# A graph convolution kernel whose turn of the means and dense product move two batches forward in each step of layer 1

## The chip, the cores and the metric

The kernel runs on one core of a Trainium2 chip. The metric is the device time of one execution in microseconds (us). Three timed runs of the kernel before gave 2252.92, 2254.87 and 2254.50 us, a median of 2254.5 us.

## The reference, cut to what matters

6250 nodes carry 256 features each, and 206,250 edges (both directions of 100,000 drawn ones and a loop for each node) are sorted by destination. Two graph convolutions and a mixture of eight experts follow one another:

```python
def _sage_conv(x, src, dst, W_l, b_l, W_r):
    gathered = jnp.take(x, src, axis=0)
    summed = jax.ops.segment_sum(gathered, dst, num_segments=N_NODES)
    deg = jax.ops.segment_sum(jnp.ones_like(dst, dtype=x.dtype), dst, num_segments=N_NODES)
    mean_nb = summed / jnp.maximum(deg, 1.0)[:, None]
    return mean_nb @ W_l + b_l + x @ W_r

h = jax.nn.relu(_sage_conv(layernorm(x), src, dst, W1_l, b1, W1_r))      # layer 1
x = x + _sage_conv(h, src, dst, W2_l, b2, W2_r)                          # layer 2
# then x = x + experts(layernorm(x)): a gate picks 2 of 8 experts per node, each
# gelu(xf @ W1[e] + b1[e]) @ W2[e] + b2[e], weighted by a softmax over the two
```

## The kernel before, in words

The nodes are cut into 49 tiles of 128 (NT). Instead of gathering rows edge by edge, the kernel builds for each tile of destinations a block of counts, 128 sources by 128 destinations, for each of the 49 tiles of sources. VectorE (DVE) makes 0/1 matrices from the edges' keys, TensorE (PE) multiplies them into counts in PSUM, and ScalarE (ACT) copies the counts to SBUF. A tile's sums are then 49 blocks times the node table, each value held as a high and a low float16, so two products to a block. Layer 1 builds and uses the blocks; it also stores them to HBM (adj_d), and layer 2 loads them again.

Layer 1 is a loop of steps, one for each tile t. Step t sums tile t, builds the blocks of tile t+1 and finishes tile t-1. A step has 16 batches (BPT), numbered j from 0, and four engines run the same list of batches, each with its own code in a function step1 and its own insertions:

- PE, step1 (from line 1075): at each j the product of counts for batch j of tile t+1 (function count, four products at line 1029), then three blocks of sums, six products (function sums, lines 1039 and 1041; four blocks at the last j). Behind the sums of batch j == T_AT it turns tile t-1: eight products with the identity matrix bring its means and its own rows into the layout that a product needs (function turn, lines 1050 and 1054). Behind batch j == D_AT it takes the dense product of tile t-1, twelve products with the weights (function dense, line 1068). That makes 64 + 98 + 8 + 12 = 182 products to a step. A count waits until the 0/1 matrices are there (s_oh) and until the eviction before the last one is done (s_evac, two PSUM banks), a turn for the means (s_mean), a dense product for ScalarE's copies (s_tc). At its start a step waits for all 16 evictions of its own tile.
- ScalarE, step1 (from line 881): at each j the eviction of batch j (function evac, line 877). At T_AT it copies the turned tiles out of PSUM (function t_copy, lines 869 and 871). In the 16 steps from t = 2 to 17 it also squares and sums two chunks of expert weights (SQUARE_AT, line 816). In the 16 steps from t = 20 to 35 it prepares two chunks for a split into high and low halves: a scaling in place (scale_w, at SCALE_AT = 1 and 8, line 899) and a rounding to float16 (high_w, at HIGH_AT, line 906). scale_w waits for the chunk's load, high_w for the store that last used its buffer.
- DVE, step1 (from line 1488): it makes 0/1 matrices for two batches at a time, two instructions at line 1455, at most 8 batches ahead of PE (the ring). Behind the pair of batches 2 and 3 it computes the degree and the means of tile t-1 (lines 1466 to 1474), and behind the pair 12 and 13 (H_AT) the relu of tile t-1 (lines 1481 to 1486), which waits for the dense product. All of it is one queue: matrices behind a waiting relu wait too. A step begins with a copy of the keys (line 1446).
- GpSimd (POOL): in the 16 steps with high_w it subtracts the high half from the chunk (function split_w, line 675), stores both halves (line 678, split_d) and starts the load of the chunk two further on (line 669) into the buffer that it has just freed.
- SyncE (SP) stores each finished tile of blocks when its last eviction is done (line 499, 1568 KB) and, from t = 2 on, fills part of the experts' row buffer with zeros behind it (line 494, 1280 KB to xs_d). In the steps with squares it also loads the chunks to be squared.

Layer 2 and the experts' part have their own code and constants, which the change leaves alone; only their loads of layer 1's results follow layer 1.

Of the kernel before, what the change touches and what calls it, by code (L numbers as in the profile page):

```python
# [71 lines left out]
NX = NT // QT  # L72
EARLY = 3

T_AT, D_AT, M_AT, H_AT = 6, 9, 3, 12
R2_AT, T2_AT, D2_AT, X2_AT, G2_AT = 3, 8, 16, 35, 44
LOW_AT = (0, 3, 4, 6)
NORM_AT = (0, 3, 4)
# [3 lines left out]
ONE = D  # L82
LO = (D + 8, D)
Q_DVE = 4
SCALE_AT, HIGH_AT = (1, 8), (4, 11)
SQUARE_AT = (9, 13)
XT_AT, Y_AT, YW_AT = 4, 3, 5
WE = 4 * 2048
NW = 4 * NE
# [20 lines left out]
def build(nc, x, edges, W1l, b1, W1r, W2l, b2, W2r, Wg, bg, E1, eb1, E2, eb2, out):  # L110
# [10 lines left out]
    with ExitStack() as ctx:  # L121
# [644 lines left out]
        def _(act):  # L766
# [46 lines left out]
            def square_one(e, k, i):  # L813

                act.wait_ge(s_wraw[i], 32 * e + 16 * k + 16)
                act.activation(wraw[i], wraw[i], ACT.Square, accum_out=ss[:, bass.ds(4 * e + 2 * k + i + 7, 1)]
                               ).then_inc(s_wraw_used, 1)
# [63 lines left out]
            def step1(t, slot, build=True, post=True, expert=None, half=0, first=False, squares=None):  # L881

                for j in range(BPT):
# [6 lines left out]
                    if expert is not None and j in HIGH_AT:  # L890
                        high_w(expert, 2 * half + HIGH_AT.index(j), first and not half)
                    if squares is not None and j in SQUARE_AT:
                        square_one(squares, half, SQUARE_AT.index(j))

# [6 lines left out]
            def high_w(e, w, first=False):  # L901

                if not first:
                    act.wait_ge(s_whl_out[w % 2], 32 * e + 16 * (w // 2))
                act.wait_ge(s_scaled, 4 * e + w + 1)
                act.activation(w_hl[w % 2][:, 0:1024], w_in[w % 2], ACT.Copy).then_inc(s_high, 1)  # L906
# [909 lines left out]
```

## Time and profile before

| | |
|---|---|
| median of three timed runs | 2254.5 us |
| the profiled execution's own time | 2253.21 us |
| its span | 2251.7 us |
| mean granted clock of TensorE | 0.988 |
| PE busy | 2055.7 us (91%) |
| DVE busy | 1482.2 us (66%) |
| ACT busy | 1113.2 us (49%) |
| POOL busy | 573.3 us (25%) |
| dense products of layer 1 within a step | first at 155.03 us, last at 920.74 us |

The span is the time from the first to the last instruction of the profiled execution, and 1.5 us of its time lie around it. A busy share is an average over the whole execution. What follows reads layer 1 alone, in which a step is told from the next by the start of its dense product. Times of rows are microseconds from the span's start; the second number of a timeline row is how long it lasted, and a bracket tells how long the engine had been idle and what ended that.

### The profile page before, as it was taken

The numbers are of one execution on the slowest core, as the hardware profiler recorded it, in microseconds if no ns is written. First come the engines' busy times: TensorE is split into PE (matmuls) and PEld (weight loads), VectorE is DVE, ScalarE is ACT, GpSimd is POOL, SyncE is SP. The second block draws the span as 40 slices with busy tenths as digits, with TensorE's granted clock in tenths as the row PEclk, the third lists the DMA queues.
The fourth block names the chain that finished last, engine by engine and source line by source line (L and its number), as shares of the span: only waits on it lengthen the run. The fifth ranks groups of instructions, "written<-read, shape, count | busy, mean of one in ns | idle before, by whom it ended". The sixth has DMA issues, their size and how long they took to land. (4 is left out here: it accounts for less than half of the span.)

```text
span 2251.7 us, 64268 instructions
## 1 busy us (share of the span) xinstructions
PE 2055.7 (91%) x21169; PEld 1809.5 (80%) x21170; DVE 1482.2 (66%) x4192; ACT 1113.2 (49%) x2040; POOL 573.3 (25%) x475
## 2 busy tenths in 40 slices
PE   0189999989999999999999999999499999999996
PEld 0068888878888888888888888888399999999996
DVE  4886776678778777344444444444477777777775
ACT  5756666567777555233333333333244444444442
POOL 3600000035554000032222332222222222222222
PEclk9999999999999999999999999999799999999998
DMA  8326766468888454275545545454533333333332
GB/s 190 117 102 221 265 237 249 170 240 301 304 295 299 175 207 163 104 231 156 154 153 164 167 155 156 152 154 149 203 62 49 49 47 47 51 47 48 49 48 33
DMA packets 178546, 346.91 MB, mean 154 GB/s; under 512 B 39277, under 2 KB 150253, under 8 KB 165189
## 3 DMA queue, kind: packets, MB, share of 16 engines
q1 hardware_dynamic: 135637, 262.20, 35.4%
q0 software_dynamic: 35088, 67.25, 13.0%
q10 hardware_dynamic: 7776, 16.91, 2.0%
q8 instruction: 22, 0.36, 0.1%
q14 instruction: 23, 0.19, 0.0%
HBM read 164.28 MB, written 182.03 MB: 154 GB/s over the span
## 5 line engine op out<-in xcount | busy, mean ns | idle before, releaser
L1041 PE MATMUL bank<-arena 128*128 128x256 f16 x4802 | 1107.0, 273 | 0.0
L1039 PE MATMUL bank<-arena 128*128 128x257 f16 (+1 forms) x4802 | 1106.9, 273 | 0.0
L1039 PEld LDWEIGHTS bank<-arena 128*128 128x128 f16 x4802 | 469.6, 98 | 46.9
L1041 PEld LDWEIGHTS bank<-arena 128*128 128x128 f16 x4802 | 468.5, 98 | 44.8
L877 ACT ACTIVATE arena<-bank 128x392 f16<-128x392 f32 x784 | 376.6, 498 | 247.2 <-PE bank L1029 243.1
L997 ACT ACTIVATE work<-bank,eb1T,cc 128x256 f32<-128x256 f32 x448 | 252.8, 564 | 329.1 <-PE bank L1255 328.3
L1255 PE MATMUL bank<-work,arena 128*128 128x256 f16 x2688 | 367.4, 273 | 2.6 <-ACT work L989 2.6
L1271 PE MATMUL bank<-arena,work 128*128 x2688 | 366.2, 273 | 0.4 <-DVE work L1759 0.4
L1029 PE MATMUL bank<-onehots 128*128 128x98 f16 x3136 | 273.0, 210 | 37.4 <-DVE onehots L1455 29.0
L1455 DVE TENSOR_TENSOR onehots<-iota,keyt 128x1024 f16<-128x1024 f16 x392 | 291.8, 744 | 10.4 <-PE bank L1029 3.7
L754 POOL DMA_INDIRECT out_nodes<-work,ml x112 | 174.5, 1558 | 461.4 <-DVE work L1744 433.2
L1271 PEld LDWEIGHTS bank<-arena,work 128*128 128x128 f16 x2688 | 262.9, 98 | 31.1 <-issue 0.7
L1255 PEld LDWEIGHTS bank<-work,arena 128*128 x2688 | 261.3, 98 | 32.7 <-issue 2.9
L1029 PEld LDWEIGHTS bank<-onehots 128*128 128x128 f16 x3136 | 215.5, 99 | 81.8 <-issue 40.3
L711 POOL DMA_INDIRECT xs_d<-onehots,posi x98 | 98.6, 1006 | 653.2 <-DVE msum L1647 638.2
L1756 DVE TENSOR_SCALAR work<-work,scl 128x256 f16<-128x256 f32 x448 | 171.6, 383 | 115.2 <-ACT work L997 108.3
L1759 DVE SCALAR_TENSOR_TENSOR work<-work,scl 128x256 f16<-128x256 f32 x448 | 216.8, 484 | 15.9
L1455 DVE TENSOR_TENSOR onehots<-iotak,keyt 128x784 f16<-128x784 f16 x392 | 226.0, 577 | 0.0
L675 POOL TENSOR_TENSOR work<-work 128x1024 f16<-128x1024 f32 x32 | 98.1, 3066 | 148.8 <-ACT work L906 102.9
L1481 DVE SCALAR_TENSOR_TENSOR tmp<-bank,cc,biasb 128x256 f32<-128x256 f32 x49 | 23.7, 484 | 169.1 <-PE bank L1068 169.1
L1598 DVE SCALAR_TENSOR_TENSOR tmp<-bank,cc,biasb 128x256 f32<-128x256 f32 x49 | 23.7, 484 | 137.0 <-PE bank L1068 74.9
L869 ACT ACTIVATE mT<-bank 128x512 f16<-128x512 f32 x98 | 58.5, 597 | 105.2 <-PE bank L1054 105.2
(198 smaller groups left out, 1921.5 us busy)
## 6 DMA issues: line engine op xcount, KB each, us to landing
adj_d<-arena SPq DMA_DIRECT2D x47, 1568.0 KB, 5.5
arena<-adj_d SPq DMA_DIRECT2D x47, 1568.0 KB, 6.5
xs_d<-work SPq DMA_DIRECT2D x42, 1280.0 KB, 11.2
arena<-in_L_ffn_W SPq DMA_DIRECT2D x32, 512.0 KB, 4.8
work<-in_L_ffn_W POOLq DMA_DIRECT2D x32, 512.0 KB, 8.4
split_d<-work POOLq DMA_DIRECT2D x32, 512.0 KB, 7.0
work<-xs_d SPq DMA_DIRECT2D x56, 256.0 KB, 2.7
arena<-split_d ACTq DMA_DIRECT2D x5, 2048.0 KB, 13.3
```

What stands on the lines that cost most here:

```text
L711: pool.indirect_dma_start(xs_d, where, x2[slot], None).then_inc(s_scat[slot], 16)
L754: pool.indirect_dma_start(out, bass.IndirectOffsetOnAxis(ap=ml[slot][:, h, 0:1], axis=0), yt[slot][:, h, :], None, compute_op=ALU.add).the ...
L877: act.activation(view.rearrange("p a (s n) -> p a s n", n=GRP), cps[j % 2][:, 0:SUB * KW].rearrange("p (s a n) -> p a s n", s=SUB, n=GRP), ...
L997: act.activation(gel[c % 2], hps[c % 4][:, 0:FT], ACT.Gelu, bias=eb1T[:, bass.ds(e, 1), c], scale=cc[:, 3:4]).then_inc(s_gel, 1)
L1029: last = pe.matmul(cps[j % 2][:, g * KW:(g + 1) * KW], oh1[:, j % RING, g, :], oh2[:, j % RING, g, :], start=True, stop=True)
L1039: pe.matmul(into[:, 0:width], block, table[:, a, 0:width], start=(a == 0), stop=False, skip_group_check=True)
L1041: last = pe.matmul(into[:, 0:D], block, table[:, a, LO[layer]:LO[layer] + D], start=False, stop=(a == NT - 1), skip_group_check=True)
L1255: last = pe.matmul(hps[c % 4][:, 0:FT], w[wa], xT[slot][:, 2 * rb + k, :], start=(n == 0), stop=(n == 5))
L1271: last = pe.matmul(yps[slot][:, h, :], ghl[c % 4][:, ga, h * P:(h + 1) * P], w, start=(c == 0 and h == 0 and (ga, wb) == (0, 0)), stop=(c ...
L1455: last = dve.tensor_tensor(oh[:, j % RING:j % RING + WIDE, :, :].rearrange("p r s (n a) -> p (r s) n a", a=2), ids[:, :].rearrange("p (s n ...
L1756: dve.tensor_scalar(ghl[c % 4][:, 0, :], gel[c % 2], scl[:, S_G:S_G + 1], None, ALU.mult).then_inc(s_gh, 1)
L1759: dve.scalar_tensor_tensor(out=ghl[c % 4][:, 1, :], in0=gel[c % 2], scalar=scl[:, S_G:S_G + 1], in1=ghl[c % 4][:, 0, :], op0=ALU.mult, op1 ...
```

## The change

Three lines of constants change. T_AT is the batch behind which the means are turned and copied, D_AT the batch behind which the dense product is taken. M_AT (means) and H_AT (relu) stay. HIGH_AT is where ScalarE rounds an expert chunk, SQUARE_AT where it squares one.

```diff
-T_AT, D_AT, M_AT, H_AT = 6, 9, 3, 12
+T_AT, D_AT, M_AT, H_AT = 4, 7, 3, 12
...
-SCALE_AT, HIGH_AT = (1, 8), (4, 11)
-SQUARE_AT = (9, 13)
+SCALE_AT, HIGH_AT = (1, 8), (6, 12)
+SQUARE_AT = (8, 12)
```

T_AT is read by PE and ScalarE, D_AT by PE alone, the other two by ScalarE alone. At equal j ScalarE's order is eviction, copies, scaling, rounding, square. No instruction is added or removed.

## Rows read from the trace of the kernel before

**Rows 1.** The page's costliest groups: busy and mean, idle before, releaser

```profile
L1029 PE MATMUL bank<-onehots 128*128 128x98 f16 x3136 | 273.0, 210 | 37.4 <-DVE onehots L1455 29.0
```

**Rows 2.** Three stretches of layer 1: length, then busy (x instructions), PEclk, DMA share, GB/s

```profile
155.03:407.30 252.27, 251.11 (x2915) 222.67 (x2913) 182.52 (x384) 169.04 (x350) 0.00 (x0) 1.00 0.66 237
485.78:735.16 249.38, 237.46 (x2732) 207.55 (x2730) 196.16 (x360) 180.12 (x329) 127.12 (x87) 1.00 0.84 296
735.16:907.16 172.00, 171.94 (x2004) 153.05 (x2002) 125.49 (x264) 97.10 (x199) 0.00 (x0) 1.00 0.47 172
```

**Rows 3.** Timeline of all engines, one step of the stretch with POOL's work

```profile
565.27 4.15 POOL L675 TENSOR_TENSOR work<-work 128x1024 f16<-128x1024 f32 x1 [4.95 <-ACT work L906]
...
568.27 1.15 ACT L899 ACTIVATE work<-work,scl 128x1024 f32<-128x1024 f32 x1
...
568.80 0.82 PE L1068 MATMUL bank<-wsplit,mT 128*128 128x256 f16 x6
...
570.31 0.48 DVE L1481 SCALAR_TENSOR_TENSOR tmp<-bank,cc,biasb 128x256 f32<-128x256 f32 x1 [2.88 <-PE bank L1068]
...
570.96 0.29 DVE L1485 TENSOR_SCALAR arena<-tmp 128x256 f32 x1 [0.16 <-DVE tmp L1481]
...
571.74 0.68 DVE L1455 TENSOR_TENSOR onehots<-iota,keyt 128x1024 f16<-128x1024 f16 x1
...
572.95 2.14 POOL L675 TENSOR_TENSOR work<-work 128x1024 f16<-128x1024 f32 x1 [1.41 <-ACT work L906]
573.25 2.39 DVE L1455 TENSOR_TENSOR onehots<-iota,keyt 128x1024 f16<-128x1024 f16 x1
...
574.30 0.34 PE L1029 MATMUL bank<-onehots 128*128 128x98 f16 x4
...
575.47 0.36 SPq L499 DMA_DIRECT2D adj_d<-arena  x1
...
576.25 0.35 PE L1029 MATMUL bank<-onehots 128*128 128x98 f16 x4 [0.73 <-DVE onehots L1455]
```

**Rows 4.** Timelines of ACT, DVE and PE, the next step up to its batch 4

```profile
577.87 1.14 ACT L899 ACTIVATE work<-work,scl 128x1024 f32<-128x1024 f32 x1
...
579.11 0.56 DVE L1455 TENSOR_TENSOR onehots<-iotak,keyt 128x784 f16<-128x784 f16 x1
...
579.73 0.35 PE L1029 MATMUL bank<-onehots 128*128 128x98 f16 x4
```

**Rows 5.** DMA issues at 570.72, 576.38 and 708.86: KB, us to landing

```profile
work<-in_L_ffn_W POOLq DMA_DIRECT2D x1, 512.0 KB, 5.0
...
xs_d<-work SPq DMA_DIRECT2D x1, 1280.0 KB, 11.9
...
work<-in_L_ffn_W POOLq DMA_DIRECT2D x1, 512.0 KB, 8.8
...
work<-in_L_ffn_W POOLq DMA_DIRECT2D x1, 512.0 KB, 9.1
```

**Rows 6.** Timeline of SP: the store of blocks near the last of these

```profile
708.27 0.35 SPq L499 DMA_DIRECT2D adj_d<-arena  x1
```

**Rows 7.** Timelines of ACT and PE, end of a step of the stretch with squares

```profile
380.31 1.05 ACT L816 ACTIVATE arena<-arena 128x1024 f32<-128x1024 f32 x1
...
381.21 0.34 PE L1029 MATMUL bank<-onehots 128*128 128x98 f16 x4
...
382.60 0.35 PE L1029 MATMUL bank<-onehots 128*128 128x98 f16 x4 [0.17 <-DVE onehots L1455]
```

**Rows 8.** Timelines of POOL and ACT: its first sum in layer 1, then the first split

```profile
116.05 3.56 POOL L641 TENSOR_TENSOR arena<-arena 128x1792 f16<-128x1792 f32 x1 [7.12 <-issue]
...
454.96 1.05 ACT L906 ACTIVATE work<-work 128x1024 f16<-128x1024 f32 x1
...
463.69 2.20 POOL L675 TENSOR_TENSOR work<-work 128x1024 f16<-128x1024 f32 x1 [45.98 <-issue]
...
476.33 1.15 ACT L899 ACTIVATE work<-work,scl 128x1024 f32<-128x1024 f32 x1 [7.13 <-DMA work<-in_L_ffn_W]
```

## The prediction, made before the changed kernel was run

> **What bounds the kernel now.** I read the page's groups first, then busy time by stretch, then one step's timeline, then DMA issues. In the groups, PE is the busiest engine, and its counts have the only idle time of note behind them: 37.4 us before line 1029, 29.0 of it ended by DVE's matrices [rows 1]. The change touches layer 1's steps alone, so I cut layer 1 at dense products [rows 2]. A step has 182 products on PE, so 2915, 2732 and 2004 are 16, 15 and 11 steps. A step lasts 252.27 / 16 = 15.77 us with squares on ScalarE, 249.38 / 15 = 16.63 us with GpSimd's splits, and 172.00 / 11 = 15.64 us with neither. In the last PE is busy for 171.94 of 172.00 us: that is PE's own pace. The clock is full (1.00) in all three. So 15 x 0.99 = 14.9 us are lost in the middle stretch and 16 x 0.13 = 2.1 us in the first, and the rest of layer 1 has nothing to give except two pauses between the stretches. Layer 2 and the experts run their own code; they start earlier or later by what layer 1 gives.
>
> In a step of the middle stretch [rows 3] the dense product starts at 568.80 (call it D). DVE, idle for 2.88 us, begins the relu at 570.31 and is back at matrices at 571.74, D + 2.94. It makes those of batches 14 and 15 and copies the next keys; there GpSimd's subtraction slips in at 572.95, and DVE's next matrix instruction lasts 2.39 us instead of 0.68. PE's last count of the step is at 574.30, its next at 576.25, after 0.73 us of waiting for that instruction's pair. Undisturbed this takes about 1.1 us: 0.18 for four products of counts and eight sums at 0.109 (the step's other batches take 0.84), plus the loop. So 0.85 us of the 0.99 is lost here. The rest is at batch 4: DVE is late behind it, its pair ends at 579.11 + 0.56 = 579.67, and the count starts at 579.73 where 576.25 + 4 x 0.84 = 579.61 was due [rows 3, 4].
>
> **The change part by part.** *Turn and dense product.* The same 8 and 12 products are issued two batches earlier, and three batches still lie between them: no busy time is added or removed on PE. The turn waits for the means. DVE makes the matrices of batches 4 and 5 behind the means in its one queue, and PE needs them for the count ahead of this turn, so the means are always there: 0. The copies stand behind eviction 4 as they stood behind 6, and the delay that they give the second-next count stays: 0. The relu's place on DVE stays, but what it waits for comes 1.68 us earlier (2 x 0.84). In the plain stretch DVE only idles less: 0.
>
> In the middle stretch this is the gain. I write c0 for the first count of the next step; undisturbed, c0 = D + 8.35 (1.31 for the dense product, seven batches at 0.84, 1.16 for the last). Before, DVE made the first matrices at D + 4.45 (573.25), and PE wanted them at D + 1.31 + 5 x 0.84 + 1.1 = D + 6.6. Now PE wants them at D + 8.35. A block of 2.4 us in this place is covered.
>
> *Rounding at 6 and 12.* These set when GpSimd works. The one at 6 stands two evictions behind the turn's copies, where the scaling at 8 stood (568.27 [rows 3]); it runs from D - 0.5 to D + 0.5. GpSimd starts about 0.2 later, D + 0.7, when DVE has nothing to do, and ends at D + 2.9 (2.14 to 2.24 us). DVE's relu then starts at D + 1.51 and its second instruction at D + 2.16 (570.96): if blocked as the matrices were, until D + 2.9, DVE is 0.7 late, and its matrices for the next step end at D + 7.3 instead of 6.6. Cover is 1 us and more: 0. The one at 12: the rounding at 11 let GpSimd start at 572.95, 2.0 behind count 11, so now it asks at D + 1.31 + 3.36 + 2.0 = D + 6.7, that is c0 - 1.7. DVE may still have 0.6 us of matrices to make. If GpSimd waits for these, as at 565.27 [rows 3] (4.15 us instead of 2.14, while DVE's ran undisturbed), DVE loses nothing. If it gets in between, DVE ends at about c0 + 1.1, and the means, which could begin at c0, begin then. Before, the pair for batch 0 was done just ahead of c0 and the next pair, 1.1 us, behind it, and count 4 was 0.12 late; so now it waits about 0.25 us. Bounds per step: 0 and 0.25. I take 0.1.
>
> The Trainium skill (SBUF — State Buffer, Who interferes with whom) says that DVE with two SBUF inputs and GpSimd take one shared port pair for a whole instruction, in order of issue. The block of 2.39 us agrees. The 4.15 us does not: four of DVE's instructions passed first. By the rule the 0.25 would be paid in every step, 15 x 0.15 = 2.3 us less gain than by my 0.1.
>
> *The loads behind GpSimd.* GpSimd's second split of a step ends at c0 + 0.5 and its load is issued 1.3 later (before 575.09, 576.38), at c0 + 1.8 instead of c0 + 0.1. ScalarE wants that chunk at its scaling at 8 of the next step. Batch 8 is now behind the dense product: c0 + 8.61 (8 x 0.84, turn 0.44, dense 1.31, copies' delay 0.14), and ScalarE gets there 0.78 later (577.87 is 0.78 behind count 1 [rows 4]): c0 + 9.4. About 0.1 more is slack, since the count that an eviction behind it releases is due 2.5 us behind count 8. The load's landing: issued at 576.38, 0.91 us behind SP's store at 575.47, it took 8.8 us: store + 9.7 [rows 3, 5]. Issued at 708.86, 0.59 behind the store at 708.27, it took 9.1: again store + 9.7 [rows 5, 6]. So the queue that SP's store and fill make sets the landing, not the load's own issue; without it a load took 5.0 us [rows 5]. SP's store comes 1.17 behind the last count, which is at c0. Two loads with lags of 0.6 and 0.9 say nothing sure of one with 1.8: from landing unchanged (c0 + 9.7, a wait of 0.2 beyond the slack) to late by the whole shift of 0.9 (c0 + 10.6, a wait of 1.1). I take 0.3, near the rows. Before, the same wait was hidden by the dense product; that cover is gone. A wait at count 4 shifts batch 8 and eats the wait here, so I count 0.3 for both: 15 x (0.99 - 0.3) = 10.3 us gained. The first chunk's load is issued at D + 4.2, lands 5.0 later at D + 9.2, and its scaling is due at c0 + 1.6 = D + 10.0: 0.
>
> *Squares at 8 and 12.* The second square (1.05 us) ran behind eviction 13, and the step's last evictions came late: 381.21 to 382.60 is 1.39 us between the last count and the next step's first [rows 7], against the 1.1 to 1.2 undisturbed. One batch earlier ScalarE has caught up. The first square, now behind the dense product, occupies ScalarE no longer than the scaling of 1.14 us, which at batch 1 delays no count. 16 x 0.13 = 2.1 us gained, at worst 0. The pause that follows it ends with the step's last eviction: 0.2 gained.
>
> *The start of the splits.* The first rounding (454.96 to 456.0) came 7.7 us before GpSimd's split at 463.69, idle by "issue"; before its first sum GpSimd had idled 7.12 us in the same way [rows 8]. I read it as a fixed start-up. The rounding moves 2.4 us later (two batches, turn and copies ahead of it), the split to 466.1 and the load behind it from 467.4 to 469.8. ScalarE waited 7.13 us for that load, until 476.33, and PE with it. The load then landed 9.8 us behind the store; now it is issued 3.3 us behind it, so it lands 0 to 2.4 us later. I take 0.6 lost.
>
> **Sum.** 10.3 + 2.1 + 0.2 - 0.6 = 12.0 us. From the profiled execution's own 2253.2 that gives 2241.2; the median of the timed runs is 1.3 us above that execution, so 2242.5 is the forecast. Its own range is 2237 (no wait left in the middle stretch: 14.9 + 2.1 + 0.2) to 2249 (0.7 a step left: 15 x 0.29 = 4.4, + 2.1 + 0.2 - 1.2 = 5.5).
>
> **The rivals.** *The wait changes hands.* The chunk lands at store + 10.6, by the full shift. Each step then waits 1.1 us at batch 8 instead of 0.99 at its boundary: 15 x -0.1 + 2.3 - 1.2 = -0.4, 2255. For it: DMA is 0.84 busy in this stretch [rows 2]. Against: two lags, one landing. A milder form with 0.85 lost gives 15 x 0.14 + 2.3 - 0.6 = 3.8, 2251. *Slower.* GpSimd's second subtraction waits behind DVE's matrices until D + 7.3, which puts its load another 0.6 later, and shares the queue with SP's fill to the end: store + 11.2, 1.7 us lost a step, 15 x -0.7 + 2.3 - 2.4 = -10.6, 2265. It decides from a landing of store + 10.6 on. Against: the chunk issued at 576.38 overtook the fill, which was issued in the same window ahead of it and took 11.9 us [rows 5]. *The block stays.* DVE, late from the relu, is caught again ahead of batch 0's pair and PE still waits for it: only 2.1 + 0.2 - 0.6 = 1.7 us are gained, 2252.8. Against: from D + 4.5 + 0.7 on, a block of 2.4 us still ends by D + 8.2, ahead of D + 8.35.
>
> **How the numbers follow.** Forecast 0.75; the wait changes hands 0.11; slower 0.06; the block stays 0.03; between the forecast's own range and the milder form 0.05. 0.2% of 2254.5 is 4.5 us, about what a measurement of this kernel can tell from no change. Faster by more (below 2250) are the forecast and half of the between: 0.78. Slower by more is the slower rival and a twelfth of the exchanged wait, 0.07; within it 0.15. The range that holds 8 in 10 is 2236.5 to 2250.5.
>
> **What would show it.** Right: no matrix instruction of 2.4 us ahead of a wait of PE at a step's first count; steps of 15.6 to 16.0 us in the middle stretch and 15.64 in the first; the relu's second instruction lasting 0.7 us more; "ACT work L899 <- DMA" as the longest new wait, 0.2 to 0.6 each at batch 8. Wrong: that wait above 1 us in every step, or PE waiting for DVE at count 4 by more than 0.3, or a step in the first stretch still at 15.77 (then the square at 8 delays a count).

## The result, and the profile after

The changed kernel takes 2264.07 us (median of 6 runs, 2262.61 to 2266.54) against 2254.38 us before (6 runs beside it): a ratio of 1.0048, 95% interval 1.0038 to 1.0058. It is slower by about 10.8 us by that ratio, where 12 us faster were forecast. Its profiled execution spans 2262.4 us, 10.7 more than before.

The busy time of each engine in the same three stretches of the changed kernel, as in [rows 2] (length, then PE, PEld, DVE, ACT, POOL, granted clock, DMA share, GB/s):

```profile
153.58:403.89 250.31, 250.16 (x2915) 222.53 (x2913) 182.64 (x384) 165.73 (x349) 0.00 (x0) 1.00 0.66 239
485.80:743.80 258.00, 236.80 (x2732) 207.74 (x2730) 178.25 (x360) 180.11 (x329) 100.36 (x90) 1.00 0.81 284
743.80:915.75 171.95, 171.95 (x2005) 153.03 (x2003) 125.57 (x264) 97.11 (x199) 0.00 (x0) 1.00 0.48 177
```

The first stretch is 1.96 us shorter than before (252.27), as forecast. The plain one is the same to 0.05 us. The middle one grew from 249.38 to 258.00: a step of it takes 17.20 us instead of 16.63, where 15.9 were forecast. The dense products around the step in which the splits start stand at 459.80 and 485.78 before, 456.65 and 485.80 after, so that step grew by 3.2 us. So +8.6, +3.2 and -2.0 come to 9.8 of the 10.7 us. (The stretches are cut at dense products, which the change itself puts two batches, 1.68 us, earlier in a step, so a cut's own time is not compared with the one before, only the lengths are.)

What engines waited for in the middle stretch of the changed kernel (us in total, times, longest):

```profile
DVE deg L1466 <- PE bank L1041: 41.0, 15, 3.1
...
ACT work L899 <- DMA work<-in_L_ffn_W: 22.9, 14, 2.2
...
PE bank L1029 <- ACT arena L877: 19.1, 13, 1.9
```

Before, DVE's matrices ended PE's waits. Now DVE itself waits for PE ahead of the means in all 15 steps. ScalarE waits in 14 steps for an expert chunk, and PE waits for ScalarE's evictions behind that. One step of it, ACT, POOL, DVE, PE and SP in order of time:

```profile
571.73 2.12 POOL L675 TENSOR_TENSOR work<-work 128x1024 f16<-128x1024 f32 x1 [5.70 <-ACT work L906]
...
573.27 0.73 DVE L1485 TENSOR_SCALAR arena<-tmp 128x256 f32 x1 [0.16 <-DVE tmp L1481]
...
574.85 1.15 ACT L899 ACTIVATE work<-work,scl 128x1024 f32<-128x1024 f32 x1 [1.55 <-DMA work<-in_L_ffn_W]
...
576.53 0.34 PE L1029 MATMUL bank<-onehots 128*128 128x98 f16 x4 [1.43 <-ACT arena L877]
...
579.37 2.12 POOL L675 TENSOR_TENSOR work<-work 128x1024 f16<-128x1024 f32 x1 [3.45 <-ACT work L906]
...
580.99 0.35 PE L1029 MATMUL bank<-onehots 128*128 128x98 f16 x4
581.04 0.36 SPq L499 DMA_DIRECT2D adj_d<-arena  x1
581.64 0.56 SPq L494 DMA_DIRECT2D xs_d<-work  x1
582.17 0.56 POOL L678 DMA_DIRECT2D split_d<-work  x1 [0.68 <-POOL work L675]
582.78 0.77 POOL L669 DMA_DIRECT2D work<-in_L_ffn_W  x1
```

The row at 576.53 is the step's loss. (For 8 steps the same view names DVE as what PE's weight loads waited for. But DVE had been idle for 1.8 us before its relu in such steps, with all matrices up to batch 13 made; it is the eviction.) The count of batch 11 waits 1.43 us for an eviction that stands behind the scaling of 574.85, and the scaling has waited 1.55 us for its chunk. Such waits of ScalarE last 1.5 to 2.2 us in 13 of the 15 steps. Nothing is lost at the step's boundary any more: 580.99 comes with no wait. Of [rows 3], the matrix instruction of 2.39 us is gone; instead DVE's relu at 573.27 lasts 0.73 us (0.29 before), until GpSimd's subtraction ends at 573.85. The load for which this scaling waited was issued at 565.50, the next of its kind at 582.78 (KB, us to landing):

```profile
work<-in_L_ffn_W POOLq DMA_DIRECT2D x1, 512.0 KB, 9.3
...
work<-in_L_ffn_W POOLq DMA_DIRECT2D x1, 512.0 KB, 9.5
```

Against SP's stores at 563.66 and 581.04 they are issued 1.84 and 1.74 us behind and both land 11.2 us behind. In [rows 3, 5, 6] it was 0.6 and 0.9, and 9.7. GpSimd's store of the halves (582.17) now comes 0.53 us behind SP's fill (581.64); before, the store of the step of [rows 3] was issued at 575.77 and the fill 0.30 us behind it, at 576.07.

### The profile page after: what moved, and what is told of

The parts are those of the page before. It is cut to its first block and busy times, and to the rows that moved or that the text cites. A ratio compares the mean times of both kernels' runs of the same rounds, so it can differ in the third digit from the quotient of the medians.

```text
span 2262.4 us, 64268 instructions
## 1 busy us (share of the span) xinstructions
PE 2055.5 (91%) x21169; PEld 1810.6 (80%) x21170; DVE 1461.6 (65%) x4192; ACT 1109.6 (49%) x2040; POOL 542.5 (24%) x475
## 5 line engine op out<-in xcount | busy, mean ns | idle before, releaser
L1455 DVE TENSOR_TENSOR onehots<-iota,keyt 128x1024 f16<-128x1024 f16 x392 | 268.7, 686 | 16.9 <-PE bank L1029 9.8
L1759 DVE SCALAR_TENSOR_TENSOR work<-work,scl 128x256 f16<-128x256 f32 x448 | 216.9, 484 | 15.9
L675 POOL TENSOR_TENSOR work<-work 128x1024 f16<-128x1024 f32 x32 | 67.9, 2123 | 193.0 <-ACT work L906 144.6
L1598 DVE SCALAR_TENSOR_TENSOR tmp<-bank,cc,biasb 128x256 f32<-128x256 f32 x49 | 23.7, 484 | 137.2 <-PE bank L1068 75.2
L957 ACT ACTIVATE sd<-mv,epst 128x1 f32<-128x1 f32 x49 | 14.4, 295 | 190.3 <-DVE mv L1605 190.3
## 6 DMA issues: line engine op xcount, KB each, us to landing
xs_d<-work SPq DMA_DIRECT2D x42, 1280.0 KB, 10.8
```

What stands on the lines that cost most here:

```text
L1455: last = dve.tensor_tensor(oh[:, j % RING:j % RING + WIDE, :, :].rearrange("p r s (n a) -> p (r s) n a", a=2), ids[:, :].rearrange("p (s n ...
L1759: dve.scalar_tensor_tensor(out=ghl[c % 4][:, 1, :], in0=gel[c % 2], scalar=scl[:, S_G:S_G + 1], in1=ghl[c % 4][:, 0, :], op0=ALU.mult, op1 ...
```

## Experiments

Two theories stood at the start. **A**: moving the second rounding later delays the second chunk's load, the load lands late in the queue with SP's transfers, and ScalarE waits. **B**: the landing is as before, and only the cover that the dense product gave at batch 9 is gone. Each experiment was compared with runs of the kernel before beside it (2252.4 to 2253.8 us; 2254.4 beside the changed kernel), so its ratio says more than its time.

| kernel | time, us | ratio, 95% interval | step of the middle stretch, us |
|---|---|---|---|
| changed | 2264.07 | 1.0048 (1.0038 to 1.0058) | 17.20 |
| e1_turn_dense | 2251.30 | 1.0000 (0.9990 to 1.0009) | 16.53 |
| e2_second_rounding | 2262.83 | 1.0049 (1.0032 to 1.0066) | 17.26 |
| e3_squares | 2249.63 | 0.9987 (0.9978 to 0.9997) | 16.63 |
| e4_rounding_3_11 | 2237.97 | 0.9937 (0.9921 to 0.9954) | 15.96 |
| e5_scale10 | 2242.74 | 0.9955 (0.9939 to 0.9972) | 15.91 |
| e6_rounding_6_11 | 2243.12 | 0.9956 (0.9939 to 0.9972) | 15.94 |
| e7_load_first | 2241.89 | 0.9953 (0.9936 to 0.9970) | 15.91 |
| e8_fill_behind | 2236.64 | 0.9929 (0.9912 to 0.9945) | 15.70 |
| e9_all | 2234.17 | 0.9912 (0.9898 to 0.9925) | 15.65 |
| e10_fill_only | 2253.89 | 1.0001 (0.9991 to 1.0010) | 16.63 |

### The parts of the change, one at a time

**e1_turn_dense**, against the kernel before:

```diff
-T_AT, D_AT, M_AT, H_AT = 6, 9, 3, 12
+T_AT, D_AT, M_AT, H_AT = 4, 7, 3, 12
```

> Turn at 4 and dense product at 7 alone; roundings at 4 and 11, squares at 9 and 13 as before. Theory A (the later rounding delays the chunk's load, whose landing then holds ScalarE at batch 8): the second split's load is issued about 0.9 us behind SP's store as before and lands 9.5 to 9.7 behind it, so no wait at batch 8; but the rounding at 4 now stands behind the turn's copies and ahead of eviction 5, which holds count 7 by about 0.9 us. Step of the middle stretch 16.5 to 16.6 us, total 2252 to 2255. Theory B (the dense product's cover is what was missed, the landing is unchanged by the rounding): a wait of ScalarE for DMA of over 1 us at batch 8 in every step, steps of 17.2 us or more, total 2260 or more.

Theory A's numbers came: steps of 16.53 us, loads landing 9.6 and 9.8 us behind SP's store (issued 1.3 and 1.2 behind it), and no wait of ScalarE for DMA among the stretch's longest. What PE waits for is the other thing expected, the rounding between the copies and eviction 5 (us in total, times, longest):

```profile
PE bank L1029 <- ACT arena L877: 12.9, 14, 0.9
```

14 waits of 0.9 us take the place of the loss of 0.99 a step. The loss at the boundary itself is gone, as predicted: DVE still has a matrix instruction of 2.49 us there (576.46), and the count at 578.63 does not wait for it. So the move of the turn alone changes nothing in sum (1.0000), and without the later rounding the missing cover brings no wait for a chunk: theory B falls. (The wait of 0.9 ahead of batch 8 hides up to as much of one; e4 below shows what is left of it, 0.3 a step.) It also shows why a rounding at 4 does not go with a turn at 4.

**e2_second_rounding**, against the kernel before:

```diff
-SCALE_AT, HIGH_AT = (1, 8), (4, 11)
+SCALE_AT, HIGH_AT = (1, 8), (4, 12)
```

> The kernel before with its second rounding at 12 instead of 11, nothing else. Theory A: the second split's load is issued 1.7 us or more behind SP's store and lands 11 us or more behind it, and ScalarE waits at batch 8 although the dense product is still at 9: steps of 17.2 to 17.6 us in the middle stretch, total 2263 to 2270. Theory B: the dense product hides the landing, steps stay at 16.6 or fall, total 2250 to 2256.

One constant by one batch alone loses as much as the whole change: 2262.83 us, steps of 17.26. The load is issued 1.7 to 1.8 us behind SP's store (582.00 and 599.53, stores 580.26 and 597.69) and lands 11.3 and 11.1 behind it. ScalarE's wait for it is longer than in the changed kernel, since batch 8 comes earlier with the dense product behind 9, and part of it lies beside that product:

```profile
ACT work L899 <- DMA work<-in_L_ffn_W: 37.3, 14, 3.1
```

The total lies 0.2 us under the range that was given for it, the steps in it.

**e3_squares**, against the kernel before:

```diff
-SQUARE_AT = (9, 13)
+SQUARE_AT = (8, 12)
```

> The kernel before with its squares at 8 and 12 instead of 9 and 13, nothing else. Both theories: 16 steps of the first stretch fall from 15.77 to 15.64 us, 2.1 us gained, total 2252.3; the middle stretch stays at 16.63 us a step.

2.8 us less by the medians, 2.9 by the ratio. The first stretch of this kernel:

```profile
154.03:404.42 250.39, 250.24 (x2915) 222.58 (x2913) 182.62 (x384) 167.44 (x349) 0.00 (x0) 1.00 0.65 239
```

250.39 against 252.27 us is 1.9 of it, and PE is idle for 0.15 us in 16 steps.

### Undoing or mending the late load

**e6_rounding_6_11**, against the changed kernel:

```diff
-SCALE_AT, HIGH_AT = (1, 8), (6, 12)
+SCALE_AT, HIGH_AT = (1, 8), (6, 11)
```

> The changed kernel with only its second rounding put back to 11. Theory A (the second rounding sets the landing): landing back at 9.5 to 9.9 us behind SP's store, steps of 15.6 to 16.2 us, and the start of the splits as late as in the changed kernel: total 2239 to 2245. Rival (the first rounding at 6, not the second, is what loads the queue): steps stay at 17 us or more, total 2258 or more.

It gains 21 us on the changed kernel by one batch of one rounding. The loads land 9.9 and 9.6 us behind SP's store in turn (10.8 in the first step), and steps take 15.94 us. The first rounding, which this kernel leaves at 6, is not to blame in the middle stretch.

**e4_rounding_3_11**, against the changed kernel:

```diff
-SCALE_AT, HIGH_AT = (1, 8), (6, 12)
+SCALE_AT, HIGH_AT = (1, 8), (3, 11)
```

> The changed kernel with roundings at 3 and 11 instead of 6 and 12. Theory A: both loads go out early, the second 0.9 us behind SP's store, landing 9.7 behind it, a wait of 0 to 0.3 us at batch 8; steps of 15.65 to 15.95 us in the middle stretch, total 2236 to 2243. Theory B: the wait at batch 8 stays above 1 us with the dense product at 7, total 2255 to 2262.

2237.97 us. The second chunk's loads land 9.9 and 9.6 behind the store in turn, and ScalarE's wait at batch 8 is at most 0.04 us in one step and 0.42 to 0.50 in the next (lengths 15.64 and 16.2 in turn). One load lands 10.9 behind and costs a wait of 1.27. In the mean a step loses 0.32. That is the 0.3 which the forecast took for the changed kernel. Against e6 it is 4 to 5 us faster, with intervals that overlap; 2.2 of them are at the start of the splits, a step of 25.96 us here and of 28.12 there, and the stretch behind it is the same to 0.4 us.

**e5_scale10**, against the changed kernel:

```diff
-SCALE_AT, HIGH_AT = (1, 8), (6, 12)
+SCALE_AT, HIGH_AT = (1, 10), (6, 12)
```

> The changed kernel with its second scaling at 10 instead of 8, so that ScalarE asks for the late chunk 1.7 us later. If the wait for that chunk is the whole loss of the middle stretch: the load still lands 11.1 to 11.3 us behind SP's store, the wait shrinks to 0 to 0.3 us, steps of 15.65 to 15.9 us instead of 17.2, total 2240 to 2245 (the start of the splits still costs its 3 us). If something else in the stretch is late (DVE at count 4, evictions), steps stay above 16.5 and the total above 2252.

The landing stays where the changed kernel has it (issued 576.20, landed 9.5 later, 11.6 behind the store at 574.06; the next 11.3 behind) and the loss goes all the same, 21 us, since it is asked for later. The 0.27 us that a step still loses lie at the same chunk, for which ScalarE waits 0.5 us in every other step from the fifth on. The step in which the splits start keeps its length, 29.5 us.

### What makes the landing late

**e7_load_first**, against the changed kernel:

```diff
                 pool.wait_ge(s_low, 4 * e + w + 1)
+                if not last:
+                    load_w(e + w // 2, (w + 2) % 4)
                 pool.dma_start(split_d[bass.ds(e, 1), :, w * 2048:(w + 1) * 2048].rearrange("a p n -> (a p) n"),
                                w_hl[w % 2]).then_inc(s_whl_out[w % 2], 16)
-                if not last:
-                    load_w(e + w // 2, (w + 2) % 4)
```

> The changed kernel with GpSimd starting the next chunk's load ahead of the store of the halves instead of behind it. The load is issued 0.6 us earlier and has 512 KB less ahead of it in its own queue. If the queue ahead of the load makes its landing: 9.3 to 10.0 us behind SP's store instead of 11.2, wait at batch 8 of 0 to 0.5, total 2240 to 2248. If the landing is set by SP's fill alone, whatever stands ahead on GpSimd's side: still 11, total 2262 to 2266.

Issued at 572.69, 1.45 us behind the store at 571.24, the load took this long:

```profile
work<-in_L_ffn_W POOLq DMA_DIRECT2D x1, 512.0 KB, 8.5
```

It landed 9.95 us behind; the next landed 9.3 behind. SP's fill is still issued 0.85 us ahead of it (571.84). So the 512 KB ahead of it in GpSimd's own queue count: with the 0.3 to 0.6 us of earlier issue they are 1.2 to 1.9 us. The two are not told apart here.

**e8_fill_behind**, against the changed kernel, in the loop of SP that serves these steps:

```diff
                     store_adj(2 * i, 0)
+                    sp.wait_ge(s_evac, BPT * (2 * i) + BPT + 3)
                     fill(2 * (i - 2))
                     store_adj(2 * i + 1, 1)
+                    sp.wait_ge(s_evac, BPT * (2 * i + 1) + BPT + 3)
                     fill(2 * (i - 2) + 1)
```

> The changed kernel, but from t = 18 on SP issues its fill only when three evictions of the next step are done, some 2.5 us behind its store, so that GpSimd's store and load (1.1 and 1.7 us behind SP's store) are issued ahead of the fill instead of behind it. Theory A1 (what the 0.8 us of delay did was to put GpSimd's transfers behind the fill): landing 9.7 us or less behind SP's store, wait of 0 to 0.3, steps of 15.6 to 15.95 us, total 2238 to 2246. Theory A2 (the lag behind SP's store itself counts, at two for one): landing still 11 or more, steps of 17 us, total 2260 or more.

In this kernel SP's and GpSimd's transfers at a step's start are these (lines stand two lower than in the others):

```profile
567.35 0.36 SPq L499 DMA_DIRECT2D adj_d<-arena  x1
...
568.60 0.56 POOL L680 DMA_DIRECT2D split_d<-work  x1 [0.68 <-POOL work L677]
569.21 0.77 POOL L671 DMA_DIRECT2D work<-in_L_ffn_W  x1
...
570.74 0.58 SPq L494 DMA_DIRECT2D xs_d<-work  x1
```

and the load took

```profile
work<-in_L_ffn_W POOLq DMA_DIRECT2D x1, 512.0 KB, 7.4
```

It is issued 1.86 us behind the store, as late as in the changed kernel, and lands 9.3 behind it, not 11.2. SP's fill comes 3.4 us behind the store, somewhat later than the 2.5 that I had in mind. So the lag behind the store does not matter by itself (A2 falls); SP's fill in the queue does. The stretch's row:

```profile
480.38:715.81 235.43, 235.22 (x2733) 208.25 (x2731) 187.08 (x360) 179.17 (x330) 103.54 (x90) 1.00 0.89 311
```

PE is idle for 0.2 us in 15 steps. The Trainium skill (DMA: Bandwidth & Descriptors, Issuing engines are not separate DMA queues) says that transfers started by different engines run on the same 16 DMA engines and interleave. These runs agree: 1280 KB that SP issues move a load of GpSimd by 1.9 us.

The kernel before, with the same edit in SP, **e10_fill_only**:

> The kernel before with SP's fill from t = 18 on only behind the third eviction of the next step, nothing else. The loss of the middle stretch before was DVE's blocked matrices, not a load, so steps stay at 16.6 us: gain 0 to 3 us from the start of the splits alone, total 2249.5 to 2252.5. If the queue was already what held the kernel before, steps fall to 15.7 and the total to 2240 or less.

No gain: 2253.89 us, ratio 1.0001. Steps of the middle stretch stay at 16.56 and 16.67 us in turn. The kernel before was held by DVE's blocked matrices, not by this queue: its loads do land earlier, 9.0 and 9.3 us behind the store in turn, and no step is shorter for it. They are issued 1.0 to 1.1 us behind the store, those of e8 1.9 to 2.1, and both land 8.9 to 9.3 behind: once the fill is out of the way, the lag does not move the landing. The expected gain at the start of the splits (the step does fall, from 25.98 to 24.59 us) does not show in the total, 0.1 us above the runs beside it. Its profiled execution is 1.0 us ahead of the one before at the last dense product of layer 1, 0.5 at that of layer 2 and 0.2 at the end. Differences of this size are also chance: e3, which leaves that step as it was, has 26.52 us there.

**e9_all** puts together turn 4, dense product 7, squares 8 and 12, roundings 3 and 11, e7's and e8's edits:

> Turn at 4, dense product at 7, squares at 8 and 12 as in the changed kernel, roundings at 3 and 11, GpSimd's load ahead of its store, and SP's fill from t = 18 on only behind the third eviction of the next step. If what holds the middle stretch is the order of these transfers alone, every step of it is at PE's own pace, 15.64 us, which gives 14.9 us, squares 2.1, and the start of the splits 3 to 6 us more since its first rounding and its loads come earlier: total 2229 to 2234. If early roundings cost elsewhere (GpSimd's subtraction again in DVE's way), 2235 to 2242.

```profile
480.68:715.39 234.71, 234.71 (x2733) 208.55 (x2731) 198.92 (x360) 178.26 (x329) 132.69 (x87) 1.00 0.91 312
```

PE is never idle in the stretch: 15.65 us a step, its own pace. The step in which the splits start takes 23.6 us, 2.4 less than before, where 3 to 6 were expected, so the total ends just above the range that was expected, 2234.17 us against 2229 to 2234. Its second chunk's loads, ahead of GpSimd's store and of SP's fill, land 7.7 and 8.0 us behind SP's store in turn. It is 0.88% faster than the kernel before and beats both kernels; its interval overlaps that of e8.

## Why the prediction was wrong

*Which waits there are, and where they lie.* These steps held. DVE's block at the boundary (15 x 0.85) and its lateness at count 4 went away: the changed kernel's 580.99 has no wait, and GpSimd's second subtraction begins at 579.37, 1.6 us ahead of c0 (1.7 in the prediction), with DVE's matrices done. The relu's second instruction is longer by 0.44 us (0.7 predicted). The squares gave 1.96 us (2.1 predicted). The load is issued at c0 + 1.79 (1.8 predicted), and the wait at batch 8 was foreseen as the weak point; that it would be above 1 us in every step was the prediction's own sign of being wrong, and it was in 13 of 15.

*The step that failed: the load's landing.* I took c0 + 9.8 or so, "near the rows", and bounded it by the whole shift of its issue, c0 + 10.6. It lands at store + 11.1 to 11.6 in every step but the last (9.9), past that bound. The lag behind SP's store grew by 0.8 us in the mean (1.01 to 1.79), and the landing by 1.5 (9.66 to 11.15). The wrong reasoning was that two loads with lags of 0.6 and 0.9 and one landing showed a queue that hides the load's own issue time. They only show what holds while GpSimd's store is issued ahead of SP's fill or with it, as it was in all the steps of the kernel before. In the changed kernel the store came 0.5 to 0.7 us behind the fill in all these steps but the last (0.16), and the load had the fill's 1280 KB and its own queue's 512 KB to share the engines with. Taking away either is enough: with the fill behind (e8) the landing is 8.9 to 9.3, with the load ahead of GpSimd's store (e7) 9.2 to 10.0 and once 10.4. A shift of an issue is no upper bound for the shift of a landing when other transfers go ahead in the gap. With 11.2 in place of 9.8 the prediction's own sum gives 1.7 us lost a step instead of 0.3, that is 15 x -0.7 = -10.6 for the stretch; measured were 1.56 a step and -8.6. That was the rival called slower, with its landing of store + 11.2 and its point of decision at 10.6; it had 0.06. Half of its cause was another, though: GpSimd did not wait for DVE's matrices, it came behind them.

*The start of the splits.* The fixed start-up was right: from the first rounding's end to the first split it is 7.68 us before, 7.31 after, and 7.2 to 8.1 in all the experiments' profiles. What its load pays was mis-sized for the same reason. The row of ACT in that step of the changed kernel:

```profile
477.65 1.15 ACT L899 ACTIVATE work<-work,scl 128x1024 f32<-128x1024 f32 x1 [10.98 <-DMA work<-in_L_ffn_W]
```

Issued at 467.91, 2.9 us behind the store at 465.02, the load lands 12.6 behind it, where [rows 8] had 9.8. ScalarE waits 10.98 us instead of 7.13, PE 10.86 us behind it, and the step grew by 3.2 us against the 0.6 that I took (2.4 was my upper end). With the fill behind, in e8, the same step takes 24.20 us.

*The rivals.* That the block stays was rightly called small: in no profile with the dense product at 7 does PE wait at the boundary. For e1, where the turn moves alone, its absence was used up by the rounding that I had not looked at, since the change moves that as well.

*The rule on the shared port pair.* DVE's relu (a tensor_scalar), caught by a subtraction that had begun before it, ends 0.15 us behind that one's end (573.27 + 0.73 = 574.00 against 573.85). The Trainium skill (SBUF — State Buffer, Who interferes with whom) says that a DVE instruction in a two-port mode, which a tensor_scalar can take, contends with GpSimd, and that whoever issues first holds the shared pair for the whole instruction. The trace agrees. The case in which the rule and [rows 3] differ, a subtraction asking amid DVE's matrices, does not occur in the steady steps of the changed kernel. It cost nothing here either way.

## What to carry to other kernels

When an instruction that releases a buffer moves later, follow the load behind it to its landing, and list what the other queues issue in the gap that opens: each such transfer can get ahead of it, so the landing can move by more than the issue. A wait hidden by another engine's work should be priced with the worst landing, whether the cover is moved or not: in e2 the cover stayed and the late load cost as much. And constants that share one loop should be tried singly: here one batch of one rounding turned 10 us gained into 11 lost, while the change's headline part was worth nothing alone, and showed its gain only beside roundings that suit it (e4, e6).

## What the runs showed of the hardware that was not expected

GpSimd issues a load of 512 KB 0.6 to 0.9 us behind its own store of 512 KB, and both behind SP's store of 1568 KB. When SP issues 1280 KB more 0.8 us or more behind the load, it lands 8.9 to 9.3 us behind SP's store (e8, e10). When SP issues them within 1.2 us behind GpSimd's store or at most 0.1 us ahead of it, the load lands 9.3 to 9.9 behind. When they are issued 0.4 to 0.9 us ahead of GpSimd's store, it lands 11.1 to 11.6 behind, and 12.6 to 12.9 with 1.5 to 1.8 us, at the start of the splits. Six loads of these traces lie between (0.13 to 0.36 us ahead) and landed 9.9 to 11.1 behind, in no order: 0.16 us gave 9.91 in the changed kernel's last step with a split and 10.95 in that of e2. So the landing jumps by 1.2 us or more over a few tenths of a microsecond; what decides in between stays open.

GpSimd's subtraction takes 2.12 us alone. In the kernel before it takes up to 4.23 us, and 4.46 in e9, when it is asked for amid a run of DVE's matrix instructions, which keep their 0.7 and 0.55 us.
